# The expert stage written out tile by tile, with GpSimd left to scatter

## The chip, the cores and the metric

One core of a Trainium2 chip runs the whole program. The metric is the device time of one launch in microseconds, the median of the runs shown.

## The reference, cut to what matters

The input is 4 x 1024 tokens of 256 features. An attention layer without softmax over keys comes first (softmax over features of q and of k, then a product that is linear in the keys), and its output is added to x and normalised. Then each token is sent to one of eight experts and normalised again:

```python
scores = jnp.einsum('bsd,td->bst', x, jnp.sign(tile_sigs))   # 8 scores for each token
idx = jnp.argmax(scores, axis=-1)
all_out = jnp.einsum('bsd,tde->bste', x, W) + b[None, None]
out = jnp.take_along_axis(all_out, idx[:, :, None, None], axis=2)[:, :, 0, :]
x = _layernorm(x + out)
```

All of it is float32. No result of an expert is needed for a token that was not sent to it.

## The kernel before, in words

The 4096 tokens are 32 tiles of 128. The program has three stages.

**Keys** (function `keys` on each engine): one pass over all 32 tiles that builds the key-value sums of the four batches.

**Queries** (function `queries`): a second pass that makes the attention output, the first layer norm, the eight scores and the place of each token in a list by expert. GpSimd (POOL) scatters each finished tile of rows by an indirect DMA (line 421) into the DRAM tensor `routed_rows`, where each expert has a region of its own. A row is 256 values, then the token's number, then padding.

**Experts** (function `experts`): the regions are read back in tiles of 128 rows. A table on VectorE (lines 802 to 824) holds, for each tile, its first row (`row_tab`) and its expert (`expert`, eight of them packed into one whole number of `expert_tab`). Between the second and third stage TensorE runs 13 matmuls without use (`keep_warm(13)`, line 1035). For each tile, in this order:

- SP loads the rows into one of eight slots `xs` (line 350). It first reads four first rows from the table into registers (`first_rows`, line 343), and from the second turn of eight on it waits until ScalarE has copied the token numbers out of the four slots (`xs_id_saved`). For the first turn it reads all eight first rows and only then waits for the pads, for the filler and for the eight `row_stored` semaphores of the scatters.
- TensorE (PE) transposes the tile (two transposes, line 1047), ScalarE (ACT) copies the result out of PSUM to `xsT` (line 553), and three tiles later (`MM_LAG = 3`) PE multiplies by the expert's weights (four instructions, line 1055). The unit matrix has been added to the weights, which gives x + xW.
- VectorE (DVE) adds the bias of the expert (line 835), takes the statistics (`bn_stats`, line 846) and, for pairs of tiles, `bn_aggr` (line 852). ACT makes Ln and Exp of the variance of a pair (lines 565 and 567), DVE the product of mean and scale (line 841), and ACT normalises each tile into one of eight slots `o_sb` (line 558).
- GpSimd scatters each tile to the rows of `out` that the token numbers name (`scatter_out`, line 448). Once for four tiles it copies their numbers from `xs_id` to `out_row` (line 443) and waits for its own copy. After each scatter it waits until the scatter three tiles earlier has landed (`DEPTH = 3`, lines 453 to 458) and then raises `o_free`, for which the normalisation waits.

The stage has 40 tiles, five turns of eight. `pipelined` writes the first turn out, runs turns two to five as a loop on each engine, and writes out one more turn to drain. Inside the loop the value that a wait compares with is computed from the loop's counter in a register. The order on each engine is the order of the code.

Of the kernel before, what the change touches and what calls it, by code (L numbers as in the profile page):

```python
# [25 lines left out]
I32 = mybir.dt.int32  # L26
# [72 lines left out]
def build(nc, x, xT, Wq, Wk, WfqT, WfkT, WvT, bq, bk, bv, bfq, bfk, sigsT, W, b, out):  # L99
# [12 lines left out]
    TURNS_B = TILES_B // BODY  # L112
    GROUPS = BODY // GROUP
    MM_LAG = 3
    RING = 4
    DEPTH = 3
# [3 lines left out]
    with ExitStack() as ctx:  # L120
# [79 lines left out]
        expert = sb("expert", [P, TURNS_B + 1, BODY])  # L200
        packed = sb("packed", [P, TURNS_B + 1, BODY])
        place_value = sb("place_value", [P, BODY])
        packed_f = sb("packed_f", [P, TURNS_B + 1])
        expert_tab = sb("expert_tab", [P, TURNS_B + 1], I32)
# [5 lines left out]
        out_row = sb("out_row", [P, BODY], I32)  # L210
# [49 lines left out]
        xs_id_saved, out_row_ready, o_free = sem("xs_id_saved"), sem("out_row_ready"), sem("o_free")  # L260
# [18 lines left out]
        def load_experts(engine, turn, step, packed):  # L279

            if step == 0:
                packed.clear()
                packed.append(engine.value_load(expert_tab[0:1, bass.ds(turn, 1)], min_val=0, max_val=X ** BODY - 1))

        def expert_columns(packed, step):

            bits = X.bit_length() - 1
            return bass.ds(((packed[0] >> (bits * step)) & (X - 1)) * E, E)
# [5 lines left out]
        def _(sp):  # L294
# [46 lines left out]
            def first_rows(turn, group):  # L341

                return nc.values_load_multi_w_load_instructions(  # L343
                    row_tab[0:1, bass.ds(turn * BODY + group * GROUP, GROUP)],
                    engines=[mybir.EngineType.SP], min_val=0, max_val=FILL)[1]

            def load_rows(group, at):
                for i in range(GROUP):
                    slot = group * GROUP + i
                    sp.dma_start(xs[:, slot, :], rows[bass.ds(at[i], P), :]).then_inc(xs_loaded[slot], 16)  # L350


            at = [first_rows(0, group) for group in range(GROUPS)]
            sp.wait_ge(pads_stored, 16 * X)
            sp.wait_ge(fill_stored, 16)
            for slot in range(BODY):
                sp.wait_ge(row_stored[slot], 16 * BATCHES)
            for group in range(GROUPS):
                load_rows(group, at[group])
            with sp.Fori(1, TURNS_B) as turn:  # L360
                for group in range(GROUPS):
                    at = first_rows(turn, group)

                    sp.wait_ge(xs_id_saved, (turn - 1) * GROUPS + group + 1)
                    load_rows(group, at)
            for slot in range(BODY):
                sp.wait_ge(out_stored[slot], 16 * TURNS_B)


        @block.gpsimd  # L370
        def _(pool):
# [9 lines left out]
            pool.memset(expert[:, :, :], 0.0).then_inc(consts, 1)  # L381
# [6 lines left out]
            pool.wait_ge(consts, 13 + BODY)  # L388
# [41 lines left out]
            pool.wait_ge(consts, 13 + BODY)  # L430
# [7 lines left out]
            def scatter_out(turn):  # L438
                for slot in range(BODY):
                    if slot % GROUP == 0:  # L440

                        pool.wait_ge(xs_id_saved, turn * GROUPS + slot // GROUP + 1)
# [3 lines left out]
                    pool.wait_ge(f_normed, turn * BODY + slot + 1)  # L446
                    held(pool, turn, pool_passed)
                    pool.indirect_dma_start(  # L448
                        out=out, out_offset=bass.IndirectOffsetOnAxis(ap=out_row[:, slot:slot + 1], axis=0),
                        in_=o_sb[:, slot, :], in_offset=None, bounds_check=last_token,  # L450
                        oob_is_err=False).then_inc(out_stored[slot], 16)

                    if slot >= DEPTH:
                        pool.wait_ge(out_stored[slot - DEPTH], (turn + 1) * 16)
                        pool.sem_inc(o_free, 1)
                    elif not isinstance(turn, int):
                        pool.wait_ge(out_stored[slot - DEPTH], turn * 16)
                        pool.sem_inc(o_free, 1)

            pool.sem_inc(o_free, BODY)  # L460
            scatter_out(0)
            with pool.Fori(1, TURNS_B) as turn:
                scatter_out(turn)
# [3 lines left out]
        def _(act):  # L467
# [79 lines left out]
            def experts(turn, step):  # L547
                t = tile_at(turn, TURNS_B, step, 0)
                if t is not None:
                    r = t.slot % RING  # L550
                    wait_tiles(act, xsT_ready, t, 1)
                    wait_tiles(act, f_ready, t, 1 - RING)
                    act.copy(xsT[:, r], xsT_ps[r]).then_inc(xsT_saved, 1)  # L553
                t = tile_at(turn, TURNS_B, step, 8)
                if t is not None:
                    wait_groups(act, f_nmr, t, 1, size=2)
                    wait_tiles(act, o_free, t, 1)
                    act.activation(o_sb[:, t.slot, :], y[:, t.slot, :], ACT.Identity,  # L558
                                   scale=rstd[:, t.slot:t.slot + 1],
                                   bias=nmr[:, t.slot:t.slot + 1]).then_inc(f_normed, 1)  # L560
                t = tile_at(turn, TURNS_B, step, 6) if step % 2 == 0 else None
                if t is not None:
                    pair = slice(t.slot, t.slot + 2)
                    wait_groups(act, f_mv, t, 1, size=2)
                    act.activation(lnv[:, pair], mv[:, pair, 1], ACT.Ln, bias=eps[:, 0:1]).then_inc(f_lnv, 1)
                    wait_groups(act, f_lnv, t, 1, size=2)
                    act.activation(rstd[:, pair], lnv[:, pair], ACT.Exp, scale=-0.5).then_inc(f_rstd, 1)
                if step % GROUP == GROUP - 1:
                    t = tile_at(turn, TURNS_B, step, GROUP - 1)
                    if t is not None:  # L570

                        act.copy(xs_id[:, bass.ds(t.n, GROUP)],
                                 xs[:, t.slot:t.slot + GROUP, E].bitcast(I32)).then_inc(xs_id_saved, 1)

            pipelined(act, TURNS_B, experts)


        @block.vector
        def _(dve):

            def widen(i, loaded):
# [247 lines left out]
            def experts(turn, step):  # L829
# [14 lines left out]
                if t is not None:  # L844
                    wait_tiles(dve, f_biased, t, 1)
                    dve.bn_stats(stats[:, t.slot, :], y[:, t.slot, :]).then_inc(f_stats, 1)
# [240 lines left out]
```

## Time and profile before

| | us |
|---|---|
| median of 3 runs | 254.73 |
| lowest and highest | 253.44, 255.71 |
| span of the profiled execution | 263.0 |
| expert stage in it: first transpose of rows, end of the last scatter | 184.33, 256.76 |
| PE, POOL busy in the whole span | 210.5, 79.0 |

The span runs from the first to the last instruction of the program, and the page has no other time of that execution; it is 8.3 us longer than the median. Times below are counted from its start. A matmul's end is modelled, and busy PE is not PE at its peak. A busy POOL in `DMA_INDIRECT` is GpSimd making descriptors; the data lands later.

### The profile page before, as it was taken

How to read it: one execution, taken by the hardware profiler on the slowest of the kernel's cores; microseconds unless marked ns; L12 is line 12 of the kernel's file. 1: busy time of each engine (PE TensorE's matmuls, PEld its weight loads, DVE VectorE, ACT ScalarE, POOL GpSimd, SP SyncE). 2: the span in 40 equal slices, each digit the busy share in tenths (PEclk: the TensorE clock that was granted, in tenths of full speed). 3: DMA queues.
4: the chain of work that ended last, by engine and by line, in shares of the span. 5: the costliest groups of instructions: out<-in, count | busy, mean ns of one | idle time of the engine just before them, and what ended most of it. 6: DMA issues, size and time to landing. Idle time of an engine off the chain costs nothing.

```text
span 263.0 us, 5687 instructions
## 1 busy us (share of the span) xinstructions
PE 210.5 (80%) x1207; PEld 172.4 (66%) x1208; DVE 159.2 (61%) x681; ACT 138.8 (53%) x379; POOL 79.0 (30%) x130
## 2 busy tenths in 40 slices
PE   6889999999988979898997986818897759978000
PEld 2689898898877879686887865702685537855000
DVE  0587878777647888568686677170273735737500
ACT  1073746566643857555765665400475846938700
POOL 6000000000000005160633336541035756666670
PEclk9999999999999999799998899555999997999855
DMA  5954434625394204041321012135744536552210
GB/s 147 376 167 151 117 126 128 191 80 159 105 377 160 78 5 132 32 141 48 136 100 62 31 54 82 62 134 162 195 148 124 155 117 192 157 146 97 72 36 0
DMA packets 23582, 32.76 MB, mean 125 GB/s; under 512 B 3309, under 2 KB 17262, under 8 KB 23440
## 3 DMA queue, kind: packets, MB, share of 16 engines
q1 hardware_dynamic: 19200, 23.26, 28.5%
q0 software_dynamic: 3504, 8.66, 9.1%
q10 hardware_dynamic: 864, 0.67, 0.9%
q8 instruction: 5, 0.08, 0.1%
q14 instruction: 9, 0.07, 0.1%
HBM read 22.85 MB, written 10.78 MB: 128 GB/s over the span
## 4 chain that ended last, share of the span: by engine, by line
PE 34%; issue 23%; DVE 12%; SPq 12%; ACT 6%; DMA 4%; another core or an unknown queue 2%; POOL 2%; DVEq 1%; POOLq 1%; ACTq 0%
PE bank L915 6%; PE bank L887 6%; SPq L350 5%; SPq L343 4%; PE bank L902 4%; PE bank L991 4%; PE bank L961 2%; PE bank L1055 2%; ACT e_sb L478 2%; PE bank L974 2%; PE bank L865 2%; DMA w_raw<-in_WfkT 2%; ACT x L526 2%; POOL out L448 2%
## 5 line engine op out<-in xcount | busy, mean ns | idle before, releaser
L421 POOL DMA_INDIRECT routed_rows<-x,row_of x32 | 31.4, 983 | 131.1 <-DVE row_of L787 112.2
L448 POOL DMA_INDIRECT out<-o_sb,out_row x40 | 38.9, 973 | 28.7 <-issue 13.9
L1055 PE MATMUL bank<-w_sb,xsT 128*128 x160 | 43.7, 398 | 1.4 <-issue 0.7
L835 DVE TENSOR_TENSOR y<-bank,bias_sb 128x256 f32<-128x256 f32 x40 | 16.8, 420 | 31.2 <-PE bank L1055 26.9
L887 PE MATMUL bank<-wqc,xT_sb 128*128 128x256 f32 x128 | 34.7, 396 | 0.0
L902 PE MATMUL bank<-wkc,xTs 128*128 128x256 f32 x192 | 32.2, 304 | 2.0 <-DVE xTs L620 1.3
L915 PE MATMUL bank<-xr,e_sb 128*128 128x257 f32 x128 | 32.9, 384 | 0.7 <-issue 0.7
L1055 PEld LDWEIGHTS bank<-w_sb,xsT 128*128 128x128 f32 x160 | 28.2, 196 | 6.9 <-issue 4.5
L553 ACT COPY xsT<-bank 128x256 f32<-128x256 f32 x40 | 14.8, 371 | 31.4 <-PE bank L1047 26.8
L902 PEld LDWEIGHTS bank<-wkc,xTs 128*128 128x128 f32 x192 | 26.1, 189 | 4.4 <-DVE xTs L620 2.3
L478 ACT ACTIVATE e_sb<-neg_s,neg_max 128x256 f32<-128x256 f32 x32 | 16.3, 509 | 22.5 <-DVE neg_max L609 22.1
L518 ACT ACTIVATE e_sb<-neg_s,neg_max 128x256 f32<-128x256 f32 x32 | 16.3, 508 | 19.6 <-DVE neg_max L734 19.4
L558 ACT ACTIVATE o_sb<-y,nmr,rstd 128x256 f32<-128x256 f32 x40 | 23.7, 600 | 3.2 <-issue 1.6
L915 PEld LDWEIGHTS bank<-xr,e_sb 128*128 128x128 f32 x128 | 22.2, 189 | 3.7 <-ACT xr L484 1.2
L991 PE MATMUL bank<-kvd,eT_sb 128*128 (+1 forms) x128 | 22.1, 295 | 2.9 <-ACT eT_sb L510 2.5
L887 PEld LDWEIGHTS bank<-wqc,xT_sb 128*128 128x128 f32 x128 | 23.1, 200 | 2.0
L1047 PE MATMUL bank<-ident,xs 128*128 128x128 f32 x80 | 16.1, 283 | 8.2 <-DMA xs<-routed_rows 4.9
L484 ACT ACTIVATE xr<-x_sb,xr 128x256 f32 (+1 forms) x32 | 16.4, 512 | 10.6 <-DVE xr L626 10.6
L1047 PEld LDWEIGHTS bank<-ident,xs 128*128 128x128 f32 x80 | 10.6, 144 | 15.3 <-DMA xs<-routed_rows 6.0
L991 PEld LDWEIGHTS bank<-kvd,eT_sb 128*128 128x128 f32 x128 | 18.0, 192 | 4.0 <-issue 2.6
L974 PEld LDWEIGHTS bank<-sign,x1T 128*128 128x128 f32 x128 | 18.0, 208 | 3.6 <-ACT x1T L542 2.4
L510 ACT COPY eT_sb<-bank 128x256 f32<-128x256 f32 x32 | 11.8, 369 | 14.2 <-PE bank L1000 8.4
(121 smaller groups left out, 346.8 us busy)
## 6 DMA issues: line engine op xcount, KB each, us to landing
xT_sb<-in_xT SPq DMA_DIRECT2D x16, 512.0 KB
xs<-routed_rows SPq DMA_DIRECT2D x40, 132.0 KB
x_sb<-in_x SPq DMA_DIRECT2D x8, 512.0 KB, 3.5
w_sb<-in_W SPq DMA_DIRECT2D x2, 1024.0 KB, 8.5
bias_sb<-in_b SPq DMA_DIRECT2D x1, 1024.0 KB, 11.5
out<-o_sb,out_row POOLq DMA_INDIRECT x40
routed_rows<-filler ACTq DMA_DIRECT2D x4, 132.0 KB
routed_rows<-filler SPq DMA_DIRECT2D x4, 132.0 KB
```

Of the source, the lines that this page charges most:

```text
L421: pool.indirect_dma_start(out=rows, out_offset=bass.IndirectOffsetOnAxis(ap=row_of[:, group, i:i + 1], axis=0), in_=x1[:, slot, :], in_off ...
L448: pool.indirect_dma_start(out=out, out_offset=bass.IndirectOffsetOnAxis(ap=out_row[:, slot:slot + 1], axis=0), in_=o_sb[:, slot, :], in_of ...
L478: act.activation(e_sb[:, t.slot % GROUP, :], neg_s[:, par, :], ACT.Exp, scale=-1.0, bias=neg_max[:, par:par + 1], accum_out=zsum[:, par:pa ...
L558: act.activation(o_sb[:, t.slot, :], y[:, t.slot, :], ACT.Identity, scale=rstd[:, t.slot:t.slot + 1], bias=nmr[:, t.slot:t.slot + 1]).then ...
L835: dve.tensor_tensor(y[:, t.slot, :], f_ps[t.slot % RING], bias_sb[:, expert_columns(packed_experts, step)], ALU.add).then_inc(f_biased, 1)
L887: last = pe.matmul(proj_ps[t.slot % 2], xT_sb[:, t.slot // GROUP, c, (t.slot % GROUP) * P:(t.slot % GROUP + 1) * P], weights[:, c, :], sta ...
L902: last = pe.matmul(proj_ps[par], xTs[:, t.slot % GROUP, xi, c, :], wkc[:, wi, c, :], start=(xi + wi + c == 0), stop=((xi, c) == (1, 1)))
L915: last = pe.matmul(g_ps[h], e_sb[:, t.slot % GROUP, h * P:(h + 1) * P], xr[:, t.slot % GROUP, :], start=(t.slot == 0), stop=(t.slot == BOD ...
L974: last = pe.matmul(score_ps[:, i, :], x1T[:, i, c, :], sign[:, c, :], start=(c == 0), stop=(c == 1))
L991: last = pe.matmul(ctx_ps[par][:, h, :], eT_sb[:, par, h, :], one(kvd[:, bass.ds(t.turn, 1), h, :]), start=True, stop=True)
L1047: last = pe.transpose(xsT_ps[r][:, c, :], xs[:, t.slot, c * P:(c + 1) * P], ident[:, :])
L1055: last = pe.matmul(f_ps[r], xsT[:, r, c, :], w_sb[:, c, expert_columns(packed_experts, step)], start=(c == 0), stop=(c == 1))
```

## The change

The expert stage becomes straight-line code on every engine: 39 tiles written out one after the other (`EXPERT_TILES`, the most that 4096 rows in eight lists can fill) with every wait against a constant. The matmul follows the transpose by two tiles, not three. DVE and ACT take the aggregate, Ln, Exp and the product for four tiles at once. GpSimd scatters by the numbers in `xs_id` itself, without `out_row` and without waiting for landings; ACT waits, before it writes a slot of `o_sb`, for the landing of the scatter eight tiles earlier, and DVE waits, before it writes a slot of `y`, for the normalisation eight tiles earlier. SP reads four first rows, waits for pads, filler and scatters, loads four tiles, and reads the next four. PE and DVE read the packed experts at the first matmul and the first add of a turn. One memset on GpSimd goes.

```diff
-    MM_LAG = 3
+    EXPERT_TILES = (N + X * (P - 1)) // P
+    MM_LAG = 2
     RING = 4
-    DEPTH = 3
+    NORM_LAG = 8
...
+        def group_of(n):
+            return range(n - n % GROUP, min(n - n % GROUP + GROUP, EXPERT_TILES))
+        def ends_group(n):
+            return 0 <= n < EXPERT_TILES and n == group_of(n)[-1]
+        def group_slots(n):
+            return slice(group_of(n)[0] % BODY, group_of(n)[-1] % BODY + 1)
...
@@ SP
-            at = [first_rows(0, group) for group in range(GROUPS)]
-            sp.wait_ge(pads_stored, 16 * X)
...
+            for n in range(EXPERT_TILES):
+                if n % GROUP == 0:
+                    at = first_rows(n // GROUP)
+                if n == 0:
+                    sp.wait_ge(pads_stored, 16 * X)
+                    sp.wait_ge(fill_stored, 16)
+                    for slot in range(BODY):
+                        sp.wait_ge(row_stored[slot], 16 * BATCHES)
+                if n >= BODY and n % GROUP == 0:
+                    sp.wait_ge(xs_id_saved, n // GROUP - GROUPS + 1)
+                sp.dma_start(xs[:, n % BODY, :], rows[bass.ds(at[n % GROUP], P), :]).then_inc(xs_loaded[n % BODY], 16)
...
@@ GpSimd
-            def scatter_out(turn):
...
-                        pool.tensor_copy(out_row[:, slot:slot + GROUP],
-                                         xs_id[:, bass.ds(turn * BODY + slot, GROUP)]).then_inc(out_row_ready, 1)
-                        pool.wait_ge(out_row_ready, turn * GROUPS + slot // GROUP + 1)
...
-                    if slot >= DEPTH:
-                        pool.wait_ge(out_stored[slot - DEPTH], (turn + 1) * 16)
-                        pool.sem_inc(o_free, 1)
...
+            for n in range(EXPERT_TILES):
+                if n % GROUP == 0:
+                    pool.wait_ge(xs_id_saved, n // GROUP + 1)
+                pool.wait_ge(f_normed, n + 1)
+                pool.indirect_dma_start(
+                    out=out, out_offset=bass.IndirectOffsetOnAxis(ap=xs_id[:, n:n + 1], axis=0),
+                    in_=o_sb[:, n % BODY, :], in_offset=None, bounds_check=last_token,
+                    oob_is_err=False).then_inc(out_stored[n % BODY], 16)
...
@@ ACT
+            def experts(step):
+                n = step
+                if n < EXPERT_TILES:
+                    act.wait_ge(xsT_ready, n + 1)
+                    if n >= RING:
+                        act.wait_ge(f_ready, n - RING + 1)
+                    act.copy(xsT[:, n % RING], xsT_ps[n % RING]).then_inc(xsT_saved, 1)
+                if ends_group(n):
+                    first, last = group_of(n)[0], group_of(n)[-1]
+                    act.copy(xs_id[:, first:last + 1], xs[:, group_slots(n), E].bitcast(I32)).then_inc(xs_id_saved, 1)
+                n = step - MM_LAG - 2
+                if ends_group(n):
+                    slots = group_slots(n)
+                    act.wait_ge(f_mv, n // GROUP + 1)
+                    act.activation(lnv[:, slots], mv[:, slots, 1], ACT.Ln, bias=eps[:, 0:1]).then_inc(f_lnv, 1)
+                    act.activation(rstd[:, slots], lnv[:, slots], ACT.Exp, scale=-0.5).then_inc(f_rstd, 1)
+                n = step - NORM_LAG
+                if n >= 0:
+                    slot = n % BODY
+                    act.wait_ge(f_nmr, n // GROUP + 1)
+                    if n >= BODY:
+                        act.wait_ge(out_stored[slot], 16 * (n // BODY))
+                    act.activation(o_sb[:, slot, :], y[:, slot, :], ACT.Identity,
+                                   scale=rstd[:, slot:slot + 1],
+                                   bias=nmr[:, slot:slot + 1]).then_inc(f_normed, 1)
...
@@ DVE
+            for step in range(EXPERT_TILES + MM_LAG + 3):
+                n = step - MM_LAG
+                if 0 <= n < EXPERT_TILES:
+                    if n % BODY == 0:
+                        packed_experts = load_experts(dve, n)
+                    dve.wait_ge(f_ready, n + 1)
+                    if n >= BODY:
+                        dve.wait_ge(f_normed, n - BODY + 1)
+                    dve.tensor_tensor(y[:, n % BODY, :], f_ps[n % RING], bias_sb[:, expert_columns(packed_experts, n)],
+                                      ALU.add).then_inc(f_biased, 1)
+                n = step - MM_LAG - 2
+                if ends_group(n):
+                    dve.wait_ge(f_rstd, n // GROUP + 1)
+                    dve.scalar_tensor_tensor(out=nmr[:, slots], in0=mv[:, slots, 0], scalar=-1.0,
+                                             in1=rstd[:, slots], op0=ALU.mult, op1=ALU.mult).then_inc(f_nmr, 1)
+                n = step - MM_LAG - 1
+                if 0 <= n < EXPERT_TILES:
+                    dve.bn_stats(stats[:, n % BODY, :], y[:, n % BODY, :]).then_inc(f_stats, 1)
+                if ends_group(n):
+                    for i in group_of(n):
+                        last = dve.bn_aggr(mv[:, i % BODY, :], stats[:, i % BODY, :])
+                    last.then_inc(f_mv, 1)
...
@@ PE
+            for step in range(EXPERT_TILES + MM_LAG):
+                n = step
+                if n < EXPERT_TILES:
+                    pe.wait_ge(xs_loaded[n % BODY], 16 * (n // BODY + 1))
+                    if n >= RING:
+                        pe.wait_ge(xsT_saved, n - RING + 1)
...
+                n = step - MM_LAG
+                if n >= 0:
+                    if n % BODY == 0:
+                        packed_experts = load_experts(pe, n)
+                    pe.wait_ge(xsT_saved, n + 1)
+                    if n >= RING:
+                        pe.wait_ge(f_biased, n - RING + 1)
...
```

## Rows read from the trace of the kernel before

**Rows 1.** First line and part 1 of the page: busy time, share and instructions.

```profile
span 263.0 us, 5687 instructions
...
PE 210.5 (80%) x1207; PEld 172.4 (66%) x1208; DVE 159.2 (61%) x681; ACT 138.8 (53%) x379; POOL 79.0 (30%) x130
```

**Rows 2.** Windows, last stage: stretch, length, each engine's busy us, clock, DMA, GB/s.

```profile
184.00:200.00 16.00, 15.20 (x83) 12.53 (x84) 7.42 (x28) 9.21 (x29) 4.82 (x7) 1.00 0.55 160
200.00:234.00 34.00, 26.32 (x125) 19.99 (x123) 19.22 (x75) 22.33 (x67) 20.65 (x26) 0.95 0.49 149
234.00:244.00 10.00, 8.60 (x36) 5.44 (x34) 5.77 (x24) 7.71 (x24) 6.28 (x9) 1.00 0.38 117
244.00:257.00 13.00, 0.00 (x0) 0.00 (x0) 3.30 (x14) 4.36 (x11) 9.14 (x11) 0.67 0.16 54
```

**Rows 3.** Timeline of POOL: start, us, line, operation, what ended the idle time.

```profile
177.69 0.97 POOL L421 DMA_INDIRECT routed_rows<-x,row_of  x1 [0.30 <-issue]
...
194.17 0.98 POOL L448 DMA_INDIRECT out<-o_sb,out_row  x1 [6.87 <-ACT o_sb L558]
...
249.88 0.97 POOL L448 DMA_INDIRECT out<-o_sb,out_row  x1 [0.30 <-issue]
250.85 0.20 POOL L443 COPY out_row<-xs_id 128x4 int32 x1
251.94 0.98 POOL L448 DMA_INDIRECT out<-o_sb,out_row  x1 [0.89 <-POOL out_row L443]
...
255.79 0.97 POOL L448 DMA_INDIRECT out<-o_sb,out_row  x1 [0.30 <-issue]
```

**Rows 4.** Waits in the last stage: total us, times, longest us.

```profile
POOL out L448 <- ACT o_sb L558: 13.4, 7, 6.9
```

**Rows 5.** Timeline of PE around and in the last stage.

```profile
178.16 5.67 PE L877 MATMUL bank<-ones 128*128 128x512 bf16 x13 [4.76 <-issue]
184.33 0.44 PE L1047 MATMUL bank<-ident,xs 128*128 128x128 f32 x2 [0.50 <-DMA xs<-routed_rows]
...
186.41 1.13 PE L1055 MATMUL bank<-w_sb,xsT 128*128 x4
...
187.59 1.03 PE L1055 MATMUL bank<-w_sb,xsT 128*128 x4
...
190.84 1.03 PE L1055 MATMUL bank<-w_sb,xsT 128*128 x4
...
217.68 2.00 PE L1055 MATMUL bank<-w_sb,xsT 128*128 x4
...
240.45 3.15 PE L1055 MATMUL bank<-w_sb,xsT 128*128 x12 [0.40 <-ACT xsT L553]
```

**Rows 6.** Chain of waits, 178 to 222 us: start, us, what.

```profile
180.48 0.31 SPq L343
...
182.31 0.36 SPq L350
...
183.92 2.15 DMA xs<-routed_rows
...
196.92 0.69 SPq L343
```

**Rows 7.** Chain of waits, its end: start, us, what.

```profile
251.94 2.11 DMA out<-o_sb,out_row
```

**Rows 8.** Groups by line, last stage: count, busy us, mean ns, idle before.

```profile
L835 DVE TENSOR_TENSOR y<-bank,bias_sb 128x256 f32<-128x256 f32 x40 | 16.8, 420 | 31.2 <-PE bank L1055 26.9 <-issue 2.6 <-remote 0.3
L846 DVE BATCH_NORM_STATS2 stats<-y 128x6 f32<-128x256 f32 x40 | 16.7, 418 | 0.0
...
L565 ACT ACTIVATE lnv<-mv,eps 128x2 f32<-128x2 f32 x20 | 5.8, 292 | 1.1 <-DVE mv L852 0.7
L852 DVE BATCH_NORM_AGGREGATE mv<-stats 128x2 f32<-128x6 f32 x40 | 5.0, 166 | 2.5 <-DVE stats L846 0.3
```

**Rows 9.** Timeline of ACT: the first normalisation of the last stage.

```profile
192.79 0.60 ACT L558 ACTIVATE o_sb<-y,nmr,rstd 128x256 f32<-128x256 f32 x1 [0.20 <-DVE nmr L841]
```

More of the change, by code:

```diff
@@ L277, in store_pads, with load_experts, expert_columns @@
                 engine.dma_start(rows[bass.ds(at, P), :], filler[:, :]).then_inc(pads_stored, 16)
[L279 to L285, printed above, removed]
-            bits = X.bit_length() - 1
-            return bass.ds(((packed[0] >> (bits * step)) & (X - 1)) * E, E)
+        def load_experts(engine, n):
+            return engine.value_load(expert_tab[0:1, n // BODY:n // BODY + 1], min_val=0, max_val=X ** BODY - 1)
+        def expert_columns(packed, n):
+            bits = X.bit_length() - 1
+            return bass.ds(((packed >> (bits * (n % BODY))) & (X - 1)) * E, E)
+        def group_of(n):
[4 more added lines that the diff above has]
+            return slice(group_of(n)[0] % BODY, group_of(n)[-1] % BODY + 1)
         block = ctx.enter_context(nc.Block())
@@ L340, in _, with first_rows @@
             sp.wait_ge(table_ready, 2)
-            def first_rows(turn, group):
+            def first_rows(group):
                 return nc.values_load_multi_w_load_instructions(
-                    row_tab[0:1, bass.ds(turn * BODY + group * GROUP, GROUP)],
+                    row_tab[0:1, group * GROUP:(group + 1) * GROUP],
                     engines=[mybir.EngineType.SP], min_val=0, max_val=FILL)[1]
[L347 to L350, printed above, removed]
-            at = [first_rows(0, group) for group in range(GROUPS)]
-            sp.wait_ge(pads_stored, 16 * X)
-            sp.wait_ge(fill_stored, 16)
-            for slot in range(BODY):
[L357 to L367, printed above, removed]
+            for n in range(EXPERT_TILES):
[9 more added lines that the diff above has]
+                sp.dma_start(xs[:, n % BODY, :], rows[bass.ds(at[n % GROUP], P), :]).then_inc(xs_loaded[n % BODY], 16)
+            for slot in range(BODY):
+                sp.wait_ge(out_stored[slot], 16 * len(range(slot, EXPERT_TILES, BODY)))
         @block.gpsimd
@@ L545, in _ @@
             store_pads(act, 1)
[L547 to L573, printed above, removed]
@@ L575, in _ @@
-            pipelined(act, TURNS_B, experts)
+            def experts(step):
[7 more added lines that the diff above has]
+                    first, last = group_of(n)[0], group_of(n)[-1]
+                    act.copy(xs_id[:, first:last + 1],
+                             xs[:, group_slots(n), E].bitcast(I32)).then_inc(xs_id_saved, 1)
+                n = step - MM_LAG - 2
[3 more added lines that the diff above has]
+                    act.activation(lnv[:, slots], mv[:, slots, 1], ACT.Ln, bias=eps[:, 0:1]).then_inc(f_lnv, 1)
+                    act.wait_ge(f_lnv, n // GROUP + 1)
+                    act.activation(rstd[:, slots], lnv[:, slots], ACT.Exp, scale=-0.5).then_inc(f_rstd, 1)
[8 more added lines that the diff above has]
+                                   bias=nmr[:, slot:slot + 1]).then_inc(f_normed, 1)
@@ L578, in _ @@
+            for step in range(EXPERT_TILES + NORM_LAG):
+                experts(step)
         @block.vector
```

85 lines of the change are left out of this document (17 added, 68 removed).

## The prediction

> **What bounds the kernel now.** I read the page's busy shares first, then windows over the last stage, then the timelines of GpSimd and PE, and last the chain of waits. By the shares PE leads with 80% and GpSimd has 30% [rows 1]. By windows the last stage is not one thing: PE is busy 15.20 of 16 us at its start, 26.32 of 34 in the middle, and nothing from 244 on, where GpSimd is still busy 9.14 of 13 [rows 2]. The timelines say what that is. PE's last matmul ends at 240.45 + 3.15 = 243.6 [rows 5], GpSimd's last scatter at 255.79 + 0.97 = 256.76 [rows 3]: 13.2 us in which GpSimd works off what the others finished. So GpSimd sets the end, although it is never the busiest engine.
>
> Its time from the first scatter to the last is 255.79 - 194.17 = 61.62 us, 39 intervals. Without a copy between them two scatters stand (255.79 - 251.94) / 3 = 1.28 us apart; with the copy of the ids and the wait for it, 251.94 - 249.88 = 2.06, so a copy costs 0.78 [rows 3]. Nine copies lie between first and last scatter (the tenth is before the first): 39 x 1.28 = 49.9, 9 x 0.78 = 7.0, together 56.9. The other 4.7 is GpSimd waiting for a normalised tile: 13.4 - 6.9 = 6.5 us in six later waits, less the 0.30 that stands before any scatter [rows 3, 4].
>
> **The parts of the change.**
>
> *One tile fewer*: one scatter, 1.28. The tile's PE work (1.08, from 190.84 - 187.59 for three tiles [rows 5]) lies beside GpSimd.
>
> *No id copies*: 7.0 on GpSimd's path. Scatters without a copy between them keep 0.30 of idle already in the routing stage, with no landing waits there [rows 3], so I expect 1.28 and not less. The landing waits that go cost nothing now: a scatter lands about 2.11 after its start [rows 7], under the 3.84 that three scatters take. The new wait on `xs_id` is met four steps before GpSimd comes to it.
>
> *Starvation*, 4.7: GpSimd waits because PE stops, and PE stops because rows come late. SP reads its table in steps of 0.69 while the scatters run, against 0.31 and less before them [rows 6]. In the new kernel the matmuls need 1.08 a tile and GpSimd 1.28, so each group of four builds 0.8 us of lead; with PE's idle time of the middle stretch (34 - 26.32 = 7.7 [rows 2]) against 39 x 0.20 = 7.8 of lead, nearly all of the 4.7 goes even if the late rows stay. But I can't tell from one execution how much of it the timed runs have: bounds 0 and 4.7.
>
> *Start of the stage.* SP's second read of four first rows, 180.48 to nearly 182.31 [rows 6], moves behind the first four loads. Rows scattered last start at 177.69 [rows 3] and land, by 2.11, before 180.48, so the first load comes between 0 and 1.83 earlier; I take 1.4, because the waits and the address remain. The warm-up matmuls end at 178.16 + 5.67 = 183.83, so the first transpose gains 0.5 at most. The first expert matmul needs three transposes now, not four: before, the fourth tile landed at 183.92 + 2.15 = 186.07 [rows 6] and the matmul began at 186.41 [rows 5]; now the third lands near 184.1, the matmul begins near 184.75. The fifth matmul ends near 184.75 + 4 x 1.08 + 1.03 = 190.1, against 190.84 + 1.03 = 191.87.
>
> *Statistics by four.* The first normalisation (192.79 [rows 9]) came 0.92 after the fifth matmul, since pairs were ready earlier. Now the chain behind that matmul is add 0.42, statistics 0.42, four aggregates 0.66, Ln 0.29, an Exp like it, and the product with its hand-over, some 0.3 [rows 8]: 2.4, so 192.5. Both together: first scatter 0.3 earlier; bounds 1.2 later (if the stage starts when it did) and 1.5 earlier (if the instructions overlap as the pairs did); I take 0.4. In later groups the chain is covered by GpSimd's queue. ACT issues ten Ln and ten Exp fewer, about 5.8 us of busy time off the path.
>
> *New waits on ACT and DVE.* ACT waits for a landing eight scatters back; behind it stand the PSUM copy of the next tile and thus PE. The landing comes 2.11 after a start and is needed 8 x 1.28 = 10.2 after it, so once GpSimd lags, ACT and PE run at GpSimd's pace and still some six tiles ahead. DVE's wait for a normalisation eight tiles back is met by ACT right after the PSUM copy that its matmul needed. Both: nothing, while GpSimd is the last; their bound is the case of the clock below.
>
> *Register work, memset, longer text.* Counters and shifts for waits go on all engines: nothing on GpSimd's path. The text grows from 24 written-out tiles to 39. The written-out first turn kept PE busy 15.20 of 16 us [rows 2], so I take nothing; as an upper bound one step of 0.69 [rows 6] for each turn of eight on GpSimd, 3.5.
>
> **Sum.** On the profiled execution: 1.28 + 7.0 + 4.7 + 0.4 = 13.4, from 263.0 to 249.6; without the starvation 8.7. The tail after the last scatter, 263.0 - 256.76 = 6.3, stays. The span is 8.3 above the median of 254.73, more than the 4.7, so the timed runs may lack most of the starvation. I count a quarter of it: 9.9, and 254.73 - 9.9 = **244.8**. The ends of this case are 254.73 - 13.4 = 241.3 and 254.73 - 8.7 = 246.0, with longer text and a late start up to 249.5.
>
> **Rivals.**
>
> *PE is the bound* (5%). For it: PE's 80% against GpSimd's 30%, and 15.20 of 16 at the stage's start [rows 1, 2]. Then only one tile's 1.08 and 0.4 of start are won: 253.2. Against it: the 13.2 us after the last matmul, which an engine that is off the path would not leave. The Trainium skill's Perfetto Trace Analysis, section Identifying the Most-Contended Engine, has this rule: the engine with the highest occupancy (for TensorE the weight loads' share) is the bottleneck and is to be optimised first. By it PE's weight loads with 66% stand over GpSimd's 30%, and the sum would be 1.5 instead of 9.9; this trace disagrees in the window of the tail (PE and its weight loads 0.00, POOL 9.14 of 13).
>
> *The late rows grow* (10%). SP's slow steps stand in the stretch where scatters run; with no pause between scatters there may be more. If PE's idle time of 7.7 grows by half, its last matmul ends at 243.6 - 1.1 - 1.65 + 3.9 = 244.7. Behind it come the last group's add to normalisation (about 2.8 with three aggregates) and three scatters (0.3 + 2 x 1.28 + 0.97 = 3.8): 251.3 against 256.76, 5.4 won, 249.3. Against it: the routing stage's scatters stand as close, while SP's step there was 0.31 [rows 6].
>
> *The pause at each fourth scatter stays* (7%), because it is the wait and not the copy: 7.0 are not won, 251.8. The copy itself takes 0.20, so 0.89 of idle behind it [rows 3] speaks for this; that the idle ends with the copy's own semaphore, which is gone, against.
>
> *TensorE's clock falls, slower than before* (5%). GpSimd's pace leaves PE idle 0.2 of 1.28 us. Four matmuls that take 1.03 took 2.00 after a long pause [rows 5], about the ratio of the two levels, 2.4 and 1.2 GHz; a tile then costs 2.1, over GpSimd's 1.28. If that lasts from the ninth tile on, the last matmul ends at 190.1 + 4 x 1.08 + 30 x 2.1 = 257.4 and the stage 6.6 later, 264.0: 7.3 slower, 262.0. It decides from about a dozen tiles (9.9 / 0.8). Against it: from 234 to 244 PE was busy 8.60 of 10, the same 85%, at a granted clock of 1.00 [rows 2].
>
> **Numbers.** The forecast has 73%, 241.3 to 249.5. The range 240.8 to 251.0 adds the second rival and leaves out some 17%. About 1% (2.5 us) is what this measurement can tell from no change: faster takes in the forecast, the late rows and half of the third rival, 87%; within 1% are the first rival and the rest of the third, 8%; slower is the clock, 5%.
>
> **What would show it.** Right: scatters 1.28 apart from first to last with no wider gap each fourth; last scatter's end 49.6 after the first one's start; the first `L350` load near 181 and the first scatter near 193.8; PE's last matmul well before the end, at clock 1.00. Wrong: waits of POOL on ACT that add up to several us (late rows), a gap at each fourth scatter, or matmuls of 2.0 us for four. Steps of SP of 0.69 with GpSimd never waiting would say that the starvation was covered, not cured.

## The result and the profile after

The changed kernel takes 244.22 us (244.0 to 245.2, 4 runs), against 254.08 (253.14 to 255.71) for the kernel before beside it: ratio 0.965, 95% interval 0.9587 to 0.9714. Its profiled execution has a span of 242.6 us and a time of 244.37, so it is a usual one. The execution of the kernel before that the prediction read (span 263.0) was not: two later ones, `before_again` and `before_third` below, have spans of 249.4 and 251.0 with times of 251.11 and 252.79.

The page of the changed kernel, its first line, busy times and the group of the last scatters (busy, mean ns, idle before):

```profile
span 242.6 us, 5277 instructions
...
PE 198.2 (82%) x1201; PEld 168.5 (69%) x1201; DVE 157.5 (65%) x667; ACT 132.3 (55%) x357; POOL 76.0 (31%) x118
...
L444 POOL DMA_INDIRECT out<-o_sb,xs_id x39 | 37.9, 972 | 27.6 <-ACT o_sb L556 19.1
```

PE is still the busiest over the whole span and still not what sets the end. The windows over the last stage of the changed kernel (stretch, length, busy us of PE, PEld, DVE, ACT, POOL, then the granted clock), which answer to [rows 2]:

```profile
184.00:200.00 16.00, 16.00 (x91) 13.79 (x90) 13.21 (x52) 13.29 (x40) 9.99 (x11) 1.00 0.67 193
200.00:210.00 10.00, 10.00 (x57) 8.55 (x56) 7.77 (x30) 8.41 (x26) 7.56 (x9) 1.00 0.75 224
210.00:220.00 10.00, 9.71 (x51) 7.78 (x49) 7.98 (x34) 8.01 (x24) 7.71 (x8) 1.00 0.40 127
220.00:237.00 17.00, 0.00 (x0) 0.00 (x0) 1.68 (x8) 4.67 (x10) 12.63 (x13) 0.58 0.23 79
```

PE runs almost without a hole to 219.87 (35.71 of 35.87 us busy) and GpSimd scatters for 16.6 us more, to 235.46 + 0.97. Its timeline (start, us, what, idle before) is one pattern from the first scatter to the last; where the kernel before has a pause at each fourth one [rows 3] there is nothing:

```profile
186.96 0.97 POOL L444 DMA_INDIRECT out<-o_sb,xs_id  x1 [16.01 <-ACT o_sb L556]
188.23 0.97 POOL L444 DMA_INDIRECT out<-o_sb,xs_id  x1 [0.30 <-issue]
189.51 0.97 POOL L444 DMA_INDIRECT out<-o_sb,xs_id  x1 [0.30 <-issue]
```

All 38 intervals are 1.27 or 1.28. The waits of the last stage say the same (total, times, longest): of the 19.1 us that answer to [rows 4], 16.0 stand before the first scatter, and the other ten waits are the usual 0.3 each.

```profile
POOL out L444 <- ACT o_sb L556: 19.1, 11, 16.0
ACT o_sb L556 <- DMA out<-o_sb,xs_id: 4.2, 7, 0.8
```

Since the spans differ already in how long the stages ahead take, I count from the start of the last routing scatter:

| us | last routing scatter at | to first scatter to `out` | first to last | last to end |
|---|---|---|---|---|
| before, the execution the prediction read | 177.69 | 16.48 | 61.62 | 7.24 |
| `before_again` | 169.06 | 16.69 | 56.36 | 7.24 |
| `before_third` | 169.52 | 17.91 | 56.36 | 7.24 |
| after | 169.98 | 16.98 | 48.50 | 7.16 |

From `before_third` to after the span falls by 8.41: 7.86 between the scatters, 0.93 before them, 0.08 behind, less 0.46 of later routing.

### The profile page after: what moved, and what is told of

The parts are those of the page before. It is cut to its first block, busy times and chain, and to the rows that moved or that the text cites. A ratio compares the mean times of both kernels' runs of the same rounds, so it can differ in the third digit from the quotient of the medians.

```text
span 242.6 us, 5277 instructions
## 1 busy us (share of the span) xinstructions
PE 198.2 (82%) x1201; PEld 168.5 (69%) x1201; DVE 157.5 (65%) x667; ACT 132.3 (55%) x357; POOL 76.0 (31%) x118
## 4 chain that ended last, share of the span: by engine, by line
PE 49%; issue 11%; DVE 11%; POOL 9%; DMA 9%; ACT 5%; DVEq 1%; POOLq 1%; SPq 1%; ACTq 0%
PE bank L1039 13%; PE bank L898 7%; PE bank L870 6%; DMA routed_rows<-x,row_of 5%; PE bank L885 5%; POOL out L444 4%; POOL routed_rows L423 4%; PE bank L1028 4%; PE bank L957 3%; PE bank L944 3%; DMA xT_sb<-in_xT 3%; PE bank L974 3%; ACT e_sb L462 2%; PE bank L910 2%; ACT x L510 1%
## 5 line engine op out<-in xcount | busy, mean ns | idle before, releaser
L444 POOL DMA_INDIRECT out<-o_sb,xs_id x39 | 37.9, 972 | 27.6 <-ACT o_sb L556 19.1
L1039 PE MATMUL bank<-w_sb,xsT 128*128 x156 | 40.2, 381 | 0.8 <-ACT xsT L537 0.7
L885 PE MATMUL bank<-wkc,xTs 128*128 128x256 f32 x192 | 33.5, 313 | 3.1 <-DVE wkc L579 2.4
L870 PE MATMUL bank<-wqc,xT_sb 128*128 128x256 f32 x128 | 32.9, 380 | 0.0
L885 PEld LDWEIGHTS bank<-wkc,xTs 128*128 128x128 f32 x192 | 27.4, 198 | 5.6 <-DVE wkc L579 2.8
L1039 PEld LDWEIGHTS bank<-w_sb,xsT 128*128 128x128 f32 x156 | 26.7, 190 | 3.5 <-issue 1.4
L870 PEld LDWEIGHTS bank<-wqc,xT_sb 128*128 128x128 f32 x128 | 22.0, 190 | 1.7
L510 ACT ACTIVATE x<-y,nmr,rstd 128x256 f32<-128x256 f32 x32 | 17.3, 588 | 4.4 <-POOL x L412 4.1
L957 PE MATMUL bank<-sign,x1T 128*128 128x8 f32 x128 | 17.3, 262 | 1.4 <-ACT x1T L526 1.4
L595 DVE CUSTOM_DVE_ANT_0 neg_s<-bank,bk_row 128x256 f32<-128x256 f32 x32 | 13.6, 424 | 7.0 <-PE bank L885 3.9
```

Of the source, the lines that this page charges most:

```text
L444: pool.indirect_dma_start(out=out, out_offset=bass.IndirectOffsetOnAxis(ap=xs_id[:, n:n + 1], axis=0), in_=o_sb[:, n % BODY, :], in_offset ...
L510: act.activation(x1[:, t.slot, 0:E], y[:, t.slot, :], ACT.Identity, scale=rstd[:, t.slot:t.slot + 1], bias=nmr[:, t.slot:t.slot + 1]).then ...
L870: last = pe.matmul(proj_ps[t.slot % 2], xT_sb[:, t.slot // GROUP, c, (t.slot % GROUP) * P:(t.slot % GROUP + 1) * P], weights[:, c, :], sta ...
L885: last = pe.matmul(proj_ps[par], xTs[:, t.slot % GROUP, xi, c, :], wkc[:, wi, c, :], start=(xi + wi + c == 0), stop=((xi, c) == (1, 1)))
L957: last = pe.matmul(score_ps[:, i, :], x1T[:, i, c, :], sign[:, c, :], start=(c == 0), stop=(c == 1))
L1039: last = pe.matmul(f_ps[r], xsT[:, r, c, :], w_sb[:, c, expert_columns(packed_experts, n)], start=(c == 0), stop=(c == 1))
```

## The experiments

My theory after the result: GpSimd's scatters set the end, each at 1.28 us. The open question was which part of the change took the pause at each fourth scatter away, the copies that went or the text that was written out; and what the start of the stage gives. Four kernels ran beside each other in each of three sets; the kernel before had medians of 253.54, 253.03 and 252.89 in them.

**`before_again`**, the kernel before with no edit.

> The kernel before, unchanged, for a second profile. Its profiled execution spanned 263.0 us beside a median of 254.1, and it started the warm-up matmuls at 178.2 where the changed kernel, with the same code up to there, started them at 170.4. Theory A (GpSimd's path sets the end; the first profile was a disturbed execution): the warm-up starts near 170 to 171, the span is 251 to 254, and from first to last scatter it is 57 to 59 us (39 x 1.28 + 9 x 0.78 = 56.9 and little starvation). Rival B (register work of loops and slow steps of SP and PE are what the old kernel pays, in every execution): steps of 0.69 on SP again, starvation of 4 us or more, first to last scatter 61 us or more.

Measured: 251.11, span 249.4. Theory A holds, with less than it had: 56.36 from first to last scatter and no starvation. SP's steps of about 0.7 us, which run from 192.7 to 231.6 in the execution that the prediction read, do not occur in this stage here. The pause at a fourth scatter is 2.06 to 2.11 between starts, eight times, and 1.45 once, inside the first turn, the only boundary that is written out. GpSimd never waits for a tile. Its timeline at that first boundary, at one in the middle of a later turn and at the next, where the loop jumps back:

```profile
189.58 0.97 POOL L448 DMA_INDIRECT out<-o_sb,out_row  x1 [0.30 <-issue]
190.54 0.21 POOL L443 COPY out_row<-xs_id 128x4 int32<-128x4 int32 x1
191.03 0.98 POOL L448 DMA_INDIRECT out<-o_sb,out_row  x1 [0.28 <-POOL out_row L443]
...
200.81 0.97 POOL L448 DMA_INDIRECT out<-o_sb,out_row  x1 [0.30 <-issue]
201.79 0.19 POOL L443 COPY out_row<-xs_id 128x4 int32 x1
202.87 0.98 POOL L448 DMA_INDIRECT out<-o_sb,out_row  x1 [0.89 <-ACT o_sb L558]
...
206.71 0.97 POOL L448 DMA_INDIRECT out<-o_sb,out_row  x1 [0.30 <-issue]
207.68 0.20 POOL L443 COPY out_row<-xs_id 128x4 int32 x1
208.78 0.97 POOL L448 DMA_INDIRECT out<-o_sb,out_row  x1 [0.90 <-ACT o_sb L558]
```

So the same copy and the same wait cost 0.17 in written-out code (1.45 - 1.28) and 0.78 in the loop (2.06 - 1.28). The jump itself is not it, as both boundaries of the loop show 0.9 of idle. The Trainium skill (Runtime: NRT & Kernel Launch, section Instruction fetch mechanics) says that a taken branch whose target is outside the fetched window stalls the engine. No such stall shows here; whether the loop's start lies outside that window, no run shows.

**`u_idcopy`**, after with the copies and the wait for them put back. Before it writes `out_row` again, GpSimd also waits for the landing of the scatters that read it.

```diff
+                    if n >= BODY:
+                        for slot in range(n % BODY, n % BODY + GROUP):
+                            pool.wait_ge(out_stored[slot], 16 * (n // BODY))
+                    pool.tensor_copy(out_row[:, group_slots(n)],
+                                     xs_id[:, n:group_of(n)[-1] + 1]).then_inc(out_row_ready, 1)
+                    pool.wait_ge(out_row_ready, n // GROUP + 1)
...
-                    out=out, out_offset=bass.IndirectOffsetOnAxis(ap=xs_id[:, n:n + 1], axis=0),
+                    out=out, out_offset=bass.IndirectOffsetOnAxis(ap=out_row[:, n % BODY:n % BODY + 1], axis=0),
```

> The changed kernel with one part undone: for each four tiles GpSimd copies the ids to a small tile and waits for its own copy. A: nine copies of 0.78 stand on the path, so 244.2 + 7.0 = 251.2, and each fourth interval of the scatters is 2.06, not 1.28. B: the copies hide behind the matmuls, 244 to 245.5.

Measured: 245.66 (245.46 to 247.2), ratio 0.9697 (0.962 to 0.9773); 50.16 from first to last scatter, 1.66 more than after. The first theory falls: in written-out code nine copies are worth about 1.5 (9 x 0.17), not 7.0. They are not hidden either, as the second has it: every boundary is 1.45. GpSimd at a boundary:

```profile
200.93 0.97 POOL L451 DMA_INDIRECT out<-o_sb,out_row  x1 [0.30 <-issue]
201.90 0.21 POOL L447 COPY out_row<-xs_id 128x4 int32<-128x4 int32 x1
202.38 0.98 POOL L451 DMA_INDIRECT out<-o_sb,out_row  x1 [0.28 <-DMA out<-o_sb,out_row]
```

The idle behind the copy is 0.28 where the loop had 0.89.

**`u_landing`**, after with GpSimd's wait for the landing three scatters back.

```diff
+                if n >= 3:
+                    pool.wait_ge(out_stored[(n - 3) % BODY], 16 * ((n - 3) // BODY + 1))
```

> The changed kernel with the landing waits back: after each scatter GpSimd waits for the landing of the scatter three tiles earlier. A: a landing comes some 2.3 after its start, three scatters take 3.8, so nothing: 244.2, intervals of 1.28. B (the waits were what held GpSimd): 0.2 to 0.8 for each scatter, 252 or more.

Measured: 243.98 (243.81 to 244.2), ratio 0.9615 (0.9546 to 0.9683), intervals 1.28. The landing waits cost nothing.

**`b_straight`**, the kernel before with the expert stage written out on all engines, and nothing else.

```diff
-                    elif not isinstance(turn, int):
+                    elif turn:
...
-            scatter_out(0)
-            with pool.Fori(1, TURNS_B) as turn:
+            for turn in range(TURNS_B):
...
-            pipelined(act, TURNS_B, experts)
+            written_out(TURNS_B, experts)
```

> The kernel before with one part of the change alone: the expert stage written out with constant waits (40 tiles, matmul three tiles behind, pairs, id copies, landing waits stay). A: GpSimd's path is left as it was; only starvation can go, 0 to 4.7, most likely 1: 253. B: most of the 9.9 comes from here, 245 to 248.

Measured: 248.28 (247.19 to 248.54), ratio 0.9773 (0.9698 to 0.9847). Every boundary is 1.45, first to last scatter 51.42. Writing out alone is worth 5 (56.36 - 51.42), with all copies in place.

**`b_pool_straight`**, the kernel before with GpSimd's loop alone written out (GpSimd's part of the edit above).

> Only GpSimd's scatter loop of the kernel before is written out with constant waits; the other engines keep their loops, and the id copies, landing waits, 40 tiles and pair statistics stay. Theory A (the pause at each fourth scatter is mostly GpSimd's own register work, which stands exposed behind its wait for its own copy): every interval at a group boundary is 1.45 us and not 2.06, so 8 x 0.61 = 4.9 less than before, about 248.6 us, the same as with all engines written out (248.3). Theory B (the gain of writing out came from the other engines, which feed GpSimd sooner): intervals at the boundaries stay 2.06, about 253.5 us.

Measured: 248.82 (246.66 to 249.68), ratio 0.9801 (0.9728 to 0.9873), 51.39 from first to last scatter, every boundary 1.45. So it is GpSimd's own loop; the loops of the others cost nothing that shows.

**`b_copy_ahead`**, the kernel before with its loops, the copy for the second half of a turn issued one scatter ahead of the wait for it.

```diff
+                    if slot in (0, GROUP - 1):
+                        at = 0 if slot == 0 else GROUP
+                        pool.wait_ge(xs_id_saved, turn * GROUPS + at // GROUP + 1)
+                        pool.tensor_copy(out_row[:, at:at + GROUP],
+                                         xs_id[:, bass.ds(turn * BODY + at, GROUP)]).then_inc(out_row_ready, 1)
                     if slot % GROUP == 0:
-                        pool.wait_ge(xs_id_saved, turn * GROUPS + slot // GROUP + 1)
-                        pool.tensor_copy(out_row[:, slot:slot + GROUP],
-                                         xs_id[:, bass.ds(turn * BODY + slot, GROUP)]).then_inc(out_row_ready, 1)
                         pool.wait_ge(out_row_ready, turn * GROUPS + slot // GROUP + 1)
```

> The kernel before with its loops; GpSimd's copy of the ids for tiles 4 to 7 of each turn is issued one scatter earlier than its wait, the copy for tiles 0 to 3 stays right in front of its wait. Theory A (what costs is that the wait for its own copy leaves GpSimd's sequencer no lead, so that the register work of the next scatter stands bare behind it): the boundary in the middle of a turn falls to 1.28 us, with about 1.5 one scatter earlier, while the boundary between turns stays at 2.06; 4 x 0.6 = 2.4 less, about 251.1 us. Theory B (the copy with its register address costs 0.8 wherever it stands): the pause only moves one scatter ahead, the two kinds of boundary cost alike, about 253.5 us.

Measured: 250.33, ratio 0.9889 (0.9844 to 0.9934). Both kinds of boundary stand in one timeline of GpSimd:

```profile
201.61 0.97 POOL L449 DMA_INDIRECT out<-o_sb,out_row  x1 [0.30 <-DMA out<-o_sb,out_row]
202.59 0.19 POOL L443 COPY out_row<-xs_id 128x4 int32 x1
202.94 0.98 POOL L449 DMA_INDIRECT out<-o_sb,out_row  x1 [0.16 <-POOL out_row L443]
204.23 0.97 POOL L449 DMA_INDIRECT out<-o_sb,out_row  x1 [0.30 <-issue]
...
208.06 0.97 POOL L449 DMA_INDIRECT out<-o_sb,out_row  x1 [0.30 <-issue]
209.02 0.21 POOL L443 COPY out_row<-xs_id 128x4 int32 x1
210.13 0.98 POOL L449 DMA_INDIRECT out<-o_sb,out_row  x1 [0.90 <-ACT o_sb L559]
```

With the copy ahead, 1.33 and 1.29 (202.94 - 201.61, 204.23 - 202.94); with the copy right before its wait, 2.07. The loop, its registers and the copy are the same in both. It is the wait for a copy just issued that costs, and only where the loop's own work follows it: behind the copy at 201.79 of `before_again` the records of GpSimd's sequencer show its steps for successive scatters 0.73 apart (202.01, 202.74, 203.47), and one such step lies between the copy's end and the next scatter. While a scatter of 0.97 runs, such a step is hidden. What takes the time inside it is not shown: in the loop each scatter has register arithmetic for its waits and also raises a semaphore of the loop's own (`held`, line 82), and writing out drops both.

**`u_forty`**, after with the fortieth tile.

```diff
-    EXPERT_TILES = (N + X * (P - 1)) // P
+    EXPERT_TILES = TILES_B
```

> The changed kernel with the fortieth tile put back, all else as it is. Theory A (GpSimd sets the end, and a tile costs one of its scatters): 40 scatters at 1.28 us, 245.5 us, 1.3 more than the changed kernel. Theory B (the last tile, which holds only filler here, is hidden): 244.2 us.

Measured: 246.51 (245.38 to 248.18), ratio 0.9749 (0.9681 to 0.9816); first to last scatter 49.77, 1.27 more than after. In the profiled execution, the slowest of the four (248.18), most of the remaining difference stands ahead of the stage: its last routing scatter starts at 172.20, 2.22 later than in after. The tile is worth one scatter.

**`u_sp_eight`**, after with SP reading eight first rows before its waits, as in the kernel before.

```diff
+                if n == 0:
+                    first = [first_rows(group) for group in range(GROUPS)]
...
-                    at = first_rows(n // GROUP)
+                    at = first[n // GROUP] if n < BODY else first_rows(n // GROUP)
```

> The changed kernel, but SP reads all eight first rows before it waits for pads, filler and scatters, as the kernel before did. Theory A (the moved read is worth what the prediction took, 1.4 us of the first load): the first load comes 4.6 us and not 3.3 after the start of the last routing scatter, the first scatter to out 0.5 to 1.4 us later than in the changed kernel (17.5 to 18.4 after the last routing scatter's start, instead of 17.0), about 245.0 us. Theory B (the later rows also lengthen PE's pause behind the warm-up, and TensorE's granted clock falls to 0.50 for the first expert matmuls, as it did in three of the kernels that keep the old order): matmuls of four that take about 1.8 us instead of 1.03 at the start, first scatter 1.5 to 3.5 later, 246 to 247.5 us. Theory C (the loads are hidden behind the warm-up): no change, 244.0 us.

Measured: 246.1 (245.43 to 247.11), ratio 0.9761 (0.9707 to 0.9814), no fall of the clock. The first load stands 173.94 - 169.35 = 4.59 after the last routing scatter (after: 173.26 - 169.98 = 3.28), the first scatter to `out` 18.68 after it (after: 16.98). The chain of waits of `u_sp_eight` (start, us, what) goes through SP's own steps for the first rows:

```profile
172.95 0.15 SPq L353
173.20 0.15 SPq L353
...
173.94 0.36 SPq L370
...
175.03 2.47 DMA xs<-routed_rows
```

and that of after through the landing of the last routed rows:

```profile
169.98 3.05 DMA routed_rows<-x,row_of
...
173.26 0.36 SPq L368
...
173.81 2.15 DMA xs<-routed_rows
```

The moved read gives 1.3 at the load, as theory A has it, and 1.7 at the first scatter, more than it had: the first transpose comes 1.2 later, and PE then waits 0.51 for the rows of the third tile. The time is the one that theory B had, but its mechanism did not occur.

**`u_pairs`**, after with statistics for two tiles.

```diff
+        SIZES = [2] * 20
...
-                if ends_group(n):
+                if ends_stat(n):
```

> The changed kernel with statistics for two tiles at a time instead of four; all else stays, so the first normalisation still comes eight steps behind its transpose. Theory A (four at a time delay the first scatter only by what the chain of add, statistics, four aggregates, Ln, Exp and product reaches beyond the copy of the ninth tile): first normalisation 0.8 us earlier after the first expert matmul, 7.2 instead of 8.0, later intervals unchanged at 1.28, about 243.4 us. Theory B (four at a time cost the whole 1.6 us by which the first normalisation stands later after the first matmul than in the kernel before): 6.4 after the first matmul, about 242.6 us. Theory C (the ten additional Ln and Exp slow ACT so that GpSimd waits): some intervals above 1.28, 244.5 us or more.

Measured: 244.9 (244.2 to 245.9), ratio 0.9687 (0.9625 to 0.975). First normalisation 185.18 - 177.71 = 7.47 after the first expert matmul (after: 8.00), the second scatter then waits 0.1, first to last 48.68. Statistics by four cost 0.4 at the start, which no timing here can see, and ten Ln and ten Exp more on ACT cost nothing that shows: theory C had this time, but one interval of 1.39 is all that is above 1.28.

**`s_early`**, a version meant to be better: small groups of statistics first, each normalised as soon as it can be, and PE's read of the experts ahead of the warm-up.

```diff
+        SIZES = [1, 1] + [2] * 7 + [4] * 6
...
+            return tiles[-1] + MM_LAG + 3 + n - tiles[0]
...
+            packed_experts = load_experts(pe, 0)
             keep_warm(13)
```

> The changed kernel with a shorter start: PE reads the packed experts ahead of its warm-up matmuls, the statistics go by 1, 1, 2 (seven times) and 4 tiles, and each tile is normalised five steps behind the last transpose of its group, not eight behind its own. Theory A (GpSimd alone sets the end, at 1.28 us a scatter from the first to the last, so that the time falls by just as much as the first scatters come earlier): the first scatter comes 3 to 4 us earlier after the warm-up's start (12.5 to 13.5 instead of 16.5), with one or two short waits in the first four scatters, 240.5 to 241.5 us. Theory B (PE or the late rows are by now close behind, so that an earlier first scatter only makes GpSimd wait later): waits in the middle of the stage, 243 to 244 us.

Measured: 241.68 (241.29 to 243.61), ratio 0.9566 (0.9495 to 0.9638); every run is below every one of `u_pairs` on the same chip. The warm-up starts later (1.60 after the last routing scatter, not 0.46), since the read waits for the table, so my figures from its start are not fair; from the last routing scatter the first scatter comes at 184.22 - 170.67 = 13.55, not 16.98. GpSimd, and its window of the tail:

```profile
184.22 0.97 POOL L466 DMA_INDIRECT out<-o_sb,xs_id  x1 [12.57 <-ACT o_sb L577]
185.49 0.97 POOL L466 DMA_INDIRECT out<-o_sb,xs_id  x1 [0.30 <-issue]
186.77 0.97 POOL L466 DMA_INDIRECT out<-o_sb,xs_id  x1 [0.30 <-issue]
```

```profile
220.00:237.00 17.00, 0.17 (x1) 0.00 (x0) 2.16 (x10) 4.85 (x12) 10.65 (x11) 0.59 0.18 64
```

No interval grows (48.50 again): the 3.43 arrive whole at the end, 69.21 from the last routing scatter to the end of the span against 72.64.

**`s_best`**, the same with the read behind the warm-up.

> The kernel with the shorter start, with PE's read of the packed experts not ahead of the warm-up matmuls but behind them and ahead of the first transpose. In the version before, the warm-up started 1.60 us after the last routing scatter's start instead of 0.46, since the read waited for the table. Theory A (PE's sequencer makes the read while the warm-up matmuls run): warm-up 0.5 after the last routing scatter, first transpose 0.4 to 0.9 earlier, first scatter 12.6 to 13.2 after the last routing scatter's start instead of 13.55, 240.8 to 241.3 us. Theory B (the sequencer comes to the read only when the warm-up is nearly over): first transpose 0.5 or more later, 241.7 to 242.5 us.

Measured: 241.47 (240.81 to 242.43), ratio 0.9573 (0.9516 to 0.963). The warm-up starts 0.46 after the last routing scatter again, but the first scatter stands 13.59 after it: no gain over `s_early`. Theory A fell: the warm-up starts 1.14 earlier after the last routing scatter but takes 5.55 us (`s_early`: 4.44), with a granted clock of 0.50 up to 175.00 in both, so its end and the first transpose stand where they did. The two can't be told apart, and every run of either is below every run of both given kernels, though after was timed in another set.

**`before_third`**, the kernel before once more.

> The kernel before once more, with a profile, to see what its usual execution (253 us) has that the quick one (251.1) had not. Theory A (the granted clock falls at the start of the expert stage): a stretch of two us between the warm-up and the ninth matmul with a granted clock of 0.50 to 0.80, first expert matmul to first normalisation 7.0 to 8.0 us instead of 6.37, all intervals of scatters unchanged; 252 to 253.5 us. Theory B (GpSimd waits for late rows, as in the first profile): some intervals above 2.1 that add up to 2 us or more; 253 us. Theory C (the time lies in the keys and routing stages): last routing scatter 2 us later than 169.1, expert stage unchanged; 253 us.

Measured: 252.79, span 251.0. Intervals and stages ahead are those of `before_again` (last routing scatter 0.46 later), but the first scatter comes 1.22 later. Its windows between warm-up and ninth matmul (clock third from the end), and PE there:

```profile
178.00:180.00 2.00, 1.96 (x6) 1.69 (x7) 0.00 (x0) 0.73 (x3) 0.19 (x1) 0.50 0.68 204
180.00:182.00 2.00, 2.00 (x11) 1.62 (x10) 0.42 (x1) 0.37 (x1) 0.00 (x0) 0.74 0.44 122
```

```profile
178.53 1.92 PE L1055 MATMUL bank<-w_sb,xsT 128*128 x4
```

A granted clock of 0.50, the 1.2 GHz level, where `before_again` has 1.00 (2.4 GHz), and four matmuls in 1.92 instead of 1.13. Theory A holds: 7.51 from first expert matmul to first normalisation, against 6.37. `b_straight`, `b_pool_straight` and `b_copy_ahead` show it too (7.97, 7.48 and 7.01), and none of the eight profiles of after and its variants does.

## Why the prediction came out, and where it did not

*What bounds the kernel*: right. `s_early` and `u_forty` are the proof: 3.43 earlier at the first scatter and one scatter more both show whole at the end, with PE at 82% in after. The first rival went by the busiest engine, as the Trainium skill has it (Perfetto Trace Analysis, Identifying the Most-Contended Engine: the engine of highest occupancy is to be optimised first). Over the whole span of after (weight loads 69%, GpSimd 31%) the runs disagree with it. Over the last stage alone it does not single GpSimd out either: in the kernel before ACT has 43.61 us and GpSimd 40.89 [rows 2]; in after (175.40 to 236.50) GpSimd leads with 37.90, but ACT has 37.54 and the weight loads 36.27.

*One tile fewer*, 1.28: measured 1.27.

*No id copies*, 7.0: the size was right, 7.86 - 1.27 = 6.59, but the step that failed is beside it, under register work: "nothing on GpSimd's path". The 0.78 is not a price of copy and wait. It is 0.17 for these, as in written-out code, and 0.61 of the loop's work between two scatters, which the wait for GpSimd's own copy lays bare. The trace that the prediction read had a sign of it: of the nine boundaries counted at 0.78, the first, in the written-out turn, is 199.46 - 198.01 = 1.45 there too. So the parts don't add: writing out alone gives 5.0 (`b_pool_straight`, 56.36 - 51.39), and the copies are then worth 1.66 (`u_idcopy`). `b_copy_ahead` took 3.0 (56.36 - 53.34) in the loop by moving half of the copies. What all of them would give there was not tried. My sum was saved because the change removes both. The third rival, "it is the wait and not the copy", had the better mechanism, without the loop; its 251.8 did not come, because no wait of GpSimd for itself is left.

*Starvation*, a quarter of 4.7: it is 0 in both later executions of the kernel before, as in after. The 1.2 counted for it were a mis-sized term: what one disturbed execution showed was taken in part for a property of the kernel. The execution read was also over 8 us late at the last routing scatter (177.69 against 169.06 and 169.52). That an execution whose span is 8.3 above the median is a poor base was said, but not carried far enough; why it was slow is open.

*Start of the stage and statistics by four*, 0.4 together: measured 0.93 earlier against `before_third`, 0.29 later against `before_again` and 0.50 later against the execution that the prediction read. Single steps: SP's moved read 1.3 (predicted 1.4, in part by luck: the last routed rows land 3.05 after their scatter's start, not 2.11, so the 1.83 it was taken from could not be had), but the first transpose gains 1.2 (176.04 - 169.35 = 6.69 to 5.49), not "0.5 at most", since with the old order the rows and not the warm-up came last (warm-up to 174.23, transpose at 176.04). PE's read of the packed experts, moved too and not priced by me, then stands before the first matmul, at 176.47: the matmul follows the first transpose by 177.57 - 175.47 = 2.10, in `s_best` by 1.19. Against the usual execution the clock's fall at the stage's start, which I had only as a danger of the changed kernel, was a cost of the kernel before and went; which edit took it away, if one did, is not separated: four of the six profiles of the kernel before and its variants show it.

*New waits*: nothing, as predicted, but not as told: ACT and PE did not run "at GpSimd's pace". PE took 1.08 a tile to its end, and 16 slots of `y` and `o_sb` held the lead of 13 tiles that it had at its end ("some six" predicted); ACT waited for landings 4.2 us in all. *Landing waits* and *longer text*: nothing, as predicted.

The sum of the terms as measured is 1.27 + 6.59 + 0 + 0.93 = 8.8 with `before_third`, and 7.6 with `before_again`, against the 9.9 predicted. The first comparison gave 254.08 - 244.22 = 9.86; against the kernel before in the later sets it would be 8.7 to 9.3. So at least 1 us of the agreement does not come from the working and is luck; the kernel before spreads from 251.0 to 256.2 over its runs.

## What to carry to other kernels

Find the engine that still works when the others have stopped, count its period, and see whether what starts it can come earlier: here 3.4 us at the first scatter were worth as much as any cut in the stage. In a loop with waits on registers, look for an engine that waits for its own result right before the loop's register work: here issuing it one operation earlier, or writing the loop out, took most of the pause away. When a pause can be laid to two parts of a change, run each alone before a price is put on either, because they may not add.

## What the runs showed of the hardware that I had not expected

- A wait of GpSimd for its own copy of 0.2 us costs 0.17 in written-out code and 0.78 in a loop with waits on registers; with the copy one scatter ahead of the wait, it costs 0.05 in the same loop.
- Indirect scatters of 128 rows follow each other at 1.27 to 1.28 us whether landings are awaited or not.
- The granted clock fell to 0.50 again behind a warm-up that ended at 175.03 (`before_third`, window from 178). PE had been idle 1.20, 0.32 and 0.19 us around its first transposes. In `before_again` it had been idle 1.50 and 0.60, and the clock stayed at 1.00; why is open.
